# Copying the first block product out of PSUM ahead of splitting the fourth pair of k-tiles

## What was changed

ACT's two copies (line 813) move ahead of its split of x of the fourth pair, t = 3; its split of w of that pair stays ahead of them. DVE's two copies (lines 1082 and 1084) move ahead of both of its splits of the fourth pair. The counts that each instruction waits for and gives stay the same.

```diff
             raw(1, 0, 0)
-            for t in (2, 3):
-                split_w(t)
-                split_x(t)
+            split_w(2)
+            split_x(2)
+            split_w(3)
             for m in (0, 2):
                 act.wait_ge(first_done, m + 1)
                 act.activation(out_tiles(NOT1, 1, 0, m, 1), banks(even(NOT1), m, 1), ACT.Copy).then_inc(first_act, 1)
+            split_x(3)
             act.wait_ge(transposed, 2 * BT + 2)
             raw(0, 1, 0)
...
             raw(1, 0, 2)
-            for t in (2, 3):
-                split_w(t)
-                split_x(t)
+            split_w(2)
+            split_x(2)
             dve.wait_ge(first_done, 2)
             dve.tensor_copy(out_tiles(NOT1, 1, 0, 1, 1), banks(even(NOT1), 1, 1)).then_inc(first_dve, 1)
             dve.wait_ge(used, pair(NOT1, 0, 1) + 1)
             dve.tensor_copy(out_tiles(NOT1, 1, 0, 3, 1), banks(even(NOT1), 3, 1)).then_inc(first_dve, 1)
+            split_w(3)
+            split_x(3)
             dve.wait_ge(transposed, 3 * BT)
             raw(0, 1, 2)
```

## What the kernel has to compute

```python
x_not = jnp.take(field_vectors, not_idx, axis=1)
t = jnp.tanh(jax.nn.relu(x_not @ Wn1 + bn1) @ Wn2 + bn2)
iv = field_vectors.at[:, not_idx, :].set(t)
...
v = jnp.concatenate([jnp.take(iv, pairs[:, 0], axis=1), jnp.take(iv, pairs[:, 1], axis=1)], axis=-1)
return jax.nn.relu(v @ W1 + b1) @ W2 + b2
...
return sum_res / count
```

## Where the time went without the edit

| | us |
|---|---|
| median of 3 runs | 535.41 (534.71 to 536.58) |
| the profiled execution's own time | 536.42 |
| its span in the trace | 534.6 |
| PE busy | 528.5 |
| DVE busy | 397.2 |
| POOL busy | 241.7 |
| ACT busy | 229.5 |

### Profiler output for the unedited kernel

How to read it: one execution, slowest core, us unless ns; L and a number is a source line. 1 busy time by engine, 2 the same in 40 slices (tenths; PEclk the granted TensorE clock), 3 DMA queues, 4 the chain that set the end, 5 groups by cost and what they waited for, 6 DMA issues and landing times.

```text
span 534.6 us, 6207 instructions
## 1 busy us (share of the span) xinstructions
PE 528.5 (99%) x2419; PEld 440.0 (82%) x2419; DVE 397.2 (74%) x379; ACT 229.5 (43%) x253; POOL 241.7 (45%) x195
## 2 busy tenths in 40 slices
PE   8989999999999999999999999999999999999998
PEld 8978888888888888888888888888888878888885
DVE  4868799976878797855968887867873894694742
ACT  3536344665457543535364354223223623222422
POOL 5353818258415887582544758354452740000000
PEclk9999999999999999999999999999999999999999
DMA  7996878479495958865654545878885789332200
GB/s 193 339 261 93 160 224 191 127 135 185 131 309 163 208 134 155 153 145 93 160 157 132 181 133 161 315 257 301 314 259 195 241 291 252 130 118 80 80 1 0
DMA packets 38048, 95.64 MB, mean 179 GB/s; under 512 B 4534, under 2 KB 5174, under 8 KB 38018
## 3 DMA queue, kind: packets, MB, share of 16 engines
q0 software_dynamic: 20480, 54.74, 40.8%
q1 hardware_dynamic: 17250, 40.40, 23.3%
q10 hardware_dynamic: 288, 0.09, 0.1%
HBM read 93.12 MB, written 2.10 MB: 178 GB/s over the span
## 4 chain that ended last, share of the span: by engine, by line
PE 93%; DVE 2%; ACT 2%; DMA 2%; issue 1%; POOL 0%; POOLq 0%; ACTq 0%; DVEq 0%
PE mm L541 30%; PE mm L543 30%; PE mm L542 30%; PE mm L557 2%; DMA fld<-table,field_rows_i 2%; PE mm L552 1%; ACT acc L852 1%; DVE fld L1127 0%; DVE x_lo L931 0%; DVE w_lo L918 0%; ACT w_hi L748 0%; PE mm L728 0%; POOL fld L457 0%; DVE fld L1134 0%; DVE fld L1018 0%
## 5 line engine op out<-in xcount | busy, mean ns | idle before, releaser
L541 PE MATMUL mm<-x_hi,w_hi 128*128 128x512 f32 (+1 forms) x760 | 293.1, 386 | 2.1 <-DVE w_lo L918 0.8
L543 PE MATMUL mm<-x_hi,w_lo 128*128 128x512 f32 (+1 forms) x760 | 292.3, 385 | 0.0
L542 PE MATMUL mm<-x_lo,w_hi 128*128 128x512 f32 (+1 forms) x760 | 292.3, 385 | 0.0
L541 PEld LDWEIGHTS mm<-x_hi,w_hi 128*128 128x128 f32 x760 | 142.8, 188 | 31.6 <-issue 1.4
L542 PEld LDWEIGHTS mm<-x_lo,w_hi 128*128 128x128 f32 x760 | 142.8, 188 | 28.4
L543 PEld LDWEIGHTS mm<-x_hi,w_lo 128*128 128x128 f32 x760 | 142.8, 188 | 28.3
L457 POOL DMA_INDIRECT nat<-table,quarter_rows x96 | 131.3, 1367 | 65.6 <-DVE fld L992 38.5
L748 ACT ACTIVATE w_hi<-w_ring 128x1024 fp32r<-128x1024 f32 x69 | 73.1, 1062 | 181.3 <-PE mm L543 177.0
L918 DVE TENSOR_TENSOR w_lo<-w_ring,w_hi 128x1024 fp32r<-128x1024 f32 x69 | 84.2, 1220 | 71.8 <-ACT w_hi L748 71.7
L457 POOL DMA_INDIRECT fld<-table,field_rows_i x32 | 45.8, 1432 | 47.6 <-DVE fld L1127 34.8
L992 DVE STREAM_TRANSPOSE fld<-nat 128x1024 f32<-128x1024 f32 x24 | 51.7, 2153 | 0.7 <-DMA nat<-table,quarter_rows 0.7
(11 more groups left out here) (114 smaller groups left out, 299.6 us busy)
## 6 DMA issues: line engine op xcount, KB each, us to landing
w_ring<-Wa SPq DMA_DIRECT2D x24, 512.0 KB, 4.4
w_ring<-Wo SPq DMA_DIRECT2D x24, 512.0 KB, 4.7
w_ring<-Wn SPq DMA_DIRECT2D x16, 512.0 KB, 4.9
w_sum<-Wn POOLq DMA_DIRECT2D x12, 512.0 KB, 6.0
w_sum<-Wa POOLq DMA_DIRECT2D x12, 512.0 KB, 7.3
w_ring<-Wt SPq DMA_DIRECT2D x5, 512.0 KB, 3.6
w_sum<-Wn SPq DMA_DIRECT2D x4, 512.0 KB, 6.2
w_ring<-Wn POOLq DMA_DIRECT2D x4, 512.0 KB, 9.0
```

The costliest lines, as they stand in the source:

```text
L541: pe.matmul(bank, wh, xh, start=first, stop=False, skip_group_check=True)
L542: pe.matmul(bank, wh, xl, start=False, stop=False, skip_group_check=True)
L543: return pe.matmul(bank, wl, xh, start=False, stop=last, skip_group_check=True)
```

## Forecast, written ahead of the run

PE was taken as the bound, busy 528.5 of 534.6 us, so only its stalls count. 0.94 + 0.89 + 0.13 - 0.06 = 1.9 us off the 535.41 median gives 533.5 us; range 532.5 to 535.6.

## Measured

The kernel needs nearly the same time, 0.32% less.

| | before | after |
|---|---|---|
| median, 21 runs each | 535.81 us (534.62 to 537.96) | 534.15 us (533.21 to 535.80) |
| the profiled execution's own time | 536.42 | 533.88 |
| its span | 534.6 | 532.1 |
| its PE busy | 528.5 | 527.9 |

The ratio is 0.9968, with a 95% interval of 0.9957 to 0.9979: 1.7 us faster, between 1.1 and 2.3. The forecast was 533.5 us, 1.9 us faster.

What follows compares the result with a forecast made beforehand.

Steps and rivals of the forecast that it cites:

- First stall: PE between the first block product and the third pair: waits for ACT's copy of bank 0; 0.94 us won.
- Second stall: PE at bank 1 of the third pair: waits for DVE's copy of bank 1; 0.89 us won.
- fresh start: Nine matmuls behind the bank 1 stall took 2.18 us, 2.05 at the even pace: 0.13 us saved.
- Banks 2 and 3: Copies by ACT (about 28.05) and DVE (28.6) end before PE wants them at 29.0 and 29.7: no cost.
- the fourth pair: DVE's splits of k-tile pair t=3 end 1.4 us later, at 30.95, before PE needs them: free.
- SP's load: SP's load after next, waiting for w_lo of t=3, issued at about 29.8 instead of 28.4; likely cost 0.
- t=4: Fifth k-tile pair: PE arrives at 42.49, DVE's last transposed-bank copy is seen at 42.42; the gain ends here.
- 37.68 as before: ACT's w_hi split of the fifth pair, released by the DMA sum, was to start at an unchanged time.
- The margin of 0.07 us: At the fifth pair, between PE seeing DVE's last transposed-bank copy (42.42) and PE's arrival (42.49).
- The term of 0.06: Loss at the fifth pair, for a weight load wanting to go ahead of its matmul; bounds 0 to 0.25 us.
- The late wait: PE's 0.4 us wait late in the kernel hangs on PE's own results and moves along with the gain.
- The third rival: POOL cannot write DMA descriptors during DVE's splits; fifth pair 3.8 us late, kernel slower at 537.2 us; chance 0.03.

Runs made afterwards that it cites:

- ACT's half alone: Kernel before with only ACT's copies moved ahead of its x split of the fourth pair, DVE unchanged: 538.13 us against 535.89, ratio 1.0035.
- DVE's half alone: Kernel before with only DVE's copies moved ahead of both its splits of the fourth pair, ACT unchanged: 534.75 us, ratio 0.9981.
- the runs with the late sum: Twelve POOL memsets delay the DMA sums, in the kernel before (537.67 us) and the changed kernel (538.36 us); ratio 1.0041 for each.
- the version with the copy on ACT: Changed kernel with the last copy out of the transposed banks moved from DVE to ACT: 533.79 us; beside the change, 533.71 against 534.11.

## Looking back

### Why the prediction held, and where it did not

**First stall: right, and so is its releaser.** 0.94 us were forecast, 0.92 measured. The trace put the stall down to w_lo of t=3; two operations had ended within 0.01 us, and the count in the code decided for ACT's copy. With ACT's half alone, and in the change itself, PE starts while w_lo of t=3 is unfinished or not begun; with DVE's half alone the trace itself names line 813.

**Second stall and fresh start: right.** 0.89 and 0.13 were forecast, 0.89 and 0.14 measured. The transposes were forecast at 30.40 and stand at 30.21, with everything 0.2 earlier.

**Banks 2 and 3, the fourth pair, SP's load: right.** None shows in PE's waits. SP's load left at 29.4 (forecast: about 29.8).

**t=4: right on what ends last there, wrong on when.** The step that took w_hi of t=4 at "37.68 as before" failed as a number: it started at 34.80 in the first trace of the change and at 36.44 in the second; over the ten traces without an imposed delay it lies between 34.8 and 38.7. The margin of 0.07 us was that of one execution; in the first trace of the change, with 4.69 us from w_hi to PE, the sum could have come 42.30 - 4.69 - 34.80 = 2.8 us later. That t=4 is where the gain ends, with DVE's last copy as the last thing, the runs with the late sum show. The term of 0.06 was taken from one execution as well. In the two traces of the change nothing was lost at t=4. An estimate from the ten traces: PE reaches t=4 about 15.0 us behind the start of the last matmul of the first block product in the change, so w_hi may start 15.0 - 4.69 = 10.3 behind it; it started 7.6 to 11.2 behind it, in four traces too late, by 0.2 to 0.9. That is 0.2 us on average, inside the bounds of 0 to 0.25.

**The late wait "moves along": wrong.** It was 0.4 us in the trace of before, 0 and 1.0 in two traces of the change. The prediction hung it on PE's own results; in the traces DVE's queue stands behind a wait for gathered rows, 0.85 us in the first and 1.83 in the last, and this scatters from one execution to the next. No run moved these gathers on purpose.

**The third rival, POOL held by DVE: out.** The two DMA sums were issued within 2.59 us, 1.3 each, while DVE copied and split from 27.01 to 30.56; the earlier trace rows had 1.33 and 1.21. The Trainium skill ("SBUF — State Buffer", section "Who interferes with whom") says that a VectorE instruction with two SBUF inputs contends with GpSimd only where that reads SBUF. The issue times here agree with it: the second of the two was issued under DVE's splits of the fourth pair, and both together took 2.59 us.

**What the prediction did not have: the clock.** It treated the two stalls as time lost once. In a sixth of its executions (17 of 98) the kernel before also ran at a lower mean clock. By the medians of the three comparisons these took 1.3 to 1.8 us longer than the others beside them (537.3 against 535.5 in the last). With the change there is none in 33. The trace of before, at 1.00 throughout, could not show it.

**The size.** 1.9 us were forecast, 1.7 measured, and the traces show 1.95 won at the stalls. The interval (1.1 to 2.3 us) holds all of these. That the numbers lie so close is in part luck. The executions at a lower clock, which the prediction did not have, make some 0.3 us of the mean difference (an estimate: 17 of 98, at 1.3 to 1.8 us each). Among executions at 1.00 the change is 1.4 us faster (535.53 against 534.11, side by side), half a microsecond less than was won at the stalls. Some 0.2 of that would go at t=4 by the estimate above, and the 0.4 us that the version with the copy on ACT seems to gain would speak for it; the rest is not settled, and the late wait alone scatters over 1 us.

### What to carry to other kernels

When a copy that frees a bank stands behind work that is needed later, cost each engine's queue for itself, but make the edits together: one queue put right can make the other later, as ACT's half did here. A stall taken out is kept only up to the next thing that does not follow the engine; find it (here a DMA sum, and the three operations behind it) and ask how far it scatters, since one trace shows one draw. And where two operations end at the same moment, let the counts in the code say which of them was waited for.

### What was not expected of the hardware

A pause of PE can cost more than its length. Around the end of the pause of 2.44 us (30 to 33 us) the granted clock was 0.55, and the nine matmuls behind it took 1.36 us more; with the pause filled by unused transposes the clock stayed at 1.00 and they took 2.17 us, as they had before. The kernel before, whose trace has two pauses of 0.81 and 0.73 us, had a mean clock of 0.997 in 17 of 98 executions and 1.00 in the others, the profiled one among them; without these pauses, or with them filled, it was 1.00 in all 104. And two times that looked fixed in one trace hang on DMAs whose landing differs from one execution to the next: w_hi of t=4 started between 34.8 and 38.7 us, and the late wait for x_lo was 0 to 1.0 us long.
